# Two copies instead of three in the three-head mix passes of a chain of four cross-attention blocks

**Trace summary.** The page is one execution under the profiler, slowest core; times in us unless marked ns, Lnnn a source line. Parts: engine busy times, 40 slices in busy tenths (PEclk is TensorE's granted clock), DMA queues, the critical chain, the costliest instruction groups (busy, mean ns, idle before and its releaser), DMA issues.

```text
span 1477.7 us, 22985 instructions
## 1 busy us (share of the span) xinstructions
PE 1387.4 (94%) x8827; PEld 1147.8 (78%) x8827; DVE 932.8 (63%) x2180; ACT 670.1 (45%) x1483; POOL 559.6 (38%) x699
## 2 busy tenths in 40 slices
PE   6899989999899999999999999989998999899999
PEld 5777777877688678878787887768876887798778
DVE  4677773177755776486757546776577467737771
ACT  3565665513454354534453442335434634453344
POOL 4245342022731463345235411174137314621561
PEclk8999999999999999999999999999999999999999
DMA  4122322020000000000000000000000000000000
GB/s 96 59 61 80 100 94 93 0 84 5 1 8 21 2 2 15 15 1 8 8 15 1 8 16 15 3 1 8 22 1 1 15 15 1 1 15 15 1 1 15
DMA packets 46729, 34.09 MB, mean 23 GB/s; under 512 B 21980, under 2 KB 45339, under 8 KB 46107
## 3 DMA queue, kind: packets, MB, share of 16 engines
q1 hardware_dynamic: 46571, 32.59, 7.8%
q10 hardware_dynamic: 48, 0.01, 0.0%
HBM read 23.26 MB, written 8.39 MB: 21 GB/s over the span
## 4 chain that ended last, share of the span: by engine, by line
PE 76%; DVE 7%; issue 6%; POOL 5%; ACT 3%; DMA 1%; SPq 0%; ACTq 0%; DVEq 0%; POOLq 0%
PE ps L803 11%; PE ps L795 9%; PE ps L755 8%; PE ps L842 8%; PE ps L851 8%; PE ps L774 7%; PE ps L765 6%; PE ps L727 5%; PE ps L811 5%; PE ps L713 4%; PE ps L945 1%; DVE mx L1247 1%; DVE zt L1222 1%; POOL pr L1497 1%; POOL pr L1511 1%
## 5 line engine op out<-in xcount | busy, mean ns | idle before, releaser
L1472 POOL TENSOR_TENSOR rstd<-mv,halfneg 128x1 f32<-128x1 f32 x192 | 106.6, 557 | 501.8 <-DVE mv L1214 500.7
L1511 POOL TENSOR_TENSOR pr<-mx,pr 128x616 f32<-128x616 f32 x128 | 156.2, 1220 | 212.9 <-DVE mx L1247 212.1
L1066 ACT ACTIVATE pr<-pr 128x616 f32<-128x616 f32 x224 | 159.5, 715 | 155.9 <-POOL pr L1511 89.0
L1070 ACT ACTIVATE pr<-ps 128x512 f32<-128x512 f32 x224 | 132.6, 596 | 184.6 <-PE ps L774 183.6
L803 PEld LDWEIGHTS ps<-vtab,pr 128*128 128x128 f32 (+1 forms) x1280 | 165.6, 192 | 21.8 <-ACT pr L1070 17.7
L803 PE MATMUL ps<-vtab,pr 128*128 128x102 f32 (+2 forms) x1280 | 175.3, 285 | 7.0 <-ACT pr L1070 3.5
L1311 DVE TENSOR_TENSOR xt<-xt,ps 128x256 f32<-128x256 f32 x192 | 80.2, 418 | 157.8 <-PE ps L851 70.3
L774 PE MATMUL ps<-ident,pr 128*128 128x128 f32 (+1 forms) x1120 | 160.0, 276 | 13.5 <-POOL pr L1497 5.9
L774 PEld LDWEIGHTS ps<-ident,pr 128*128 128x128 f32 (+1 forms) x1120 | 125.1, 139 | 43.2 <-ACT pr L1066 14.2
L1045 ACT ACTIVATE tt<-ps 128x256 f32<-128x256 f32 x160 | 61.0, 382 | 202.8 <-PE ps L713 202.5
L795 PE MATMUL ps<-vwo,pr 128*128 128x256 f32 (+1 forms) x640 | 149.5, 382 | 1.1 <-ACT pr L1070 0.8
(11 more groups left out here) (198 smaller groups left out, 2406.4 us busy)
## 6 DMA issues: line engine op xcount, KB each, us to landing
out_dram<-xt SPq DMA_DIRECT2D x64, 128.0 KB, 1.7
xt<-in_x_dram SPq DMA_DIRECT2D x32, 128.0 KB, 2.2
xt<-out_dram SPq DMA_DIRECT2D x32, 128.0 KB, 2.1
fc<-in_L_xattn_fc_w_dram SPq DMA_DIRECT2D x2, 1024.0 KB, 7.5
wk<-in_L_xattn_wkv_dram SPq DMA_DIRECT2D x1, 2048.0 KB, 10.0
front<-in_L_xattn_wkv_dram SPq DMA_DIRECT2D x1, 2048.0 KB, 7.7
wo<-in_L_xattn_wo_dram SPq DMA_DIRECT2D x1, 1024.0 KB, 5.2
kb<-in_L_xattn_wq_dram SPq DMA_DIRECT2D x1, 1024.0 KB, 5.0
```

Source lines behind the costliest of these rows:

```text
L1066: ac(v, v, ACT.Exp, scale=-ATTN[key[0]].scale).then_inc(done["expo"], 1)
L1070: ac(pr[:, run.lane, 0:4 * P], bank(run.lane, 0), ACT.Copy).then_inc(done["pturn_main"], 1)
L1472: p.tensor_tensor(rstd[:, lane:lane + 1], mv[:, lane, 1:2], halfneg[:, :], ALU.pow).then_inc(done["rstd"], 1)
L1511: p.tensor_tensor(p8, mx[:, run.lane, :].unsqueeze(2).to_broadcast([P, HG, KEYS]), p8, ALU.subtract).then_inc(done["below"], 1)
```

**Old kernel.**

- median of 3 runs: 1478.64 us (1478.23 to 1479.79)
- profiled execution: 1479.49 us, span 1477.7 us
- mean granted clock of TensorE: 0.995
- PE busy (matmul): 1387.4 us, 94%
- PEld busy (weight load): 1147.8 us, 78%
- DVE, ACT, POOL busy: 63%, 45%, 38%
- chain that ended last, by engine: PE 76%, DVE 7%, issue 6%, POOL 5%, ACT 3%
- chain, by line: mix L803 11%, L795 9%, L755 8%, L842 8%, L851 8%, L774 7%

**Computes.**

```python
x = _L0_xattn_ref(x, ctx_1024, ...)              # 8 heads of 32, then a state-space scan over the 1024 rows
x = _L1_xattn_ref(x, ctx_1024, ...)              # 16 heads of 64, causal
x = _L2_xattn_ref(x, ctx_1024, ctx_1024, ...)    # 16 heads of 16, mask
x = _L3_xattn_ref(x, ctx_1024, mask, ...)        # 16 heads of 16, mask, then an MLP with GELU

# the core of each block
attn = softmax(einsum('bhqd,bhkd->bhqk', q, k) * scale)
out  = einsum('bhqk,bhkd->bhqd', attn, v)        # the mix
x    = residual + out @ Wo + bo                  # L2 and L3 normalize or go on to the MLP behind it
```

**Modification.** A mix pass of L2 or L3 over three heads reads its 51 columns twice, 102 in all, instead of three times, 153. A pass over two heads still reads its 34 columns three times, also 102. L0 and L1 are not touched.

```diff
-COPIES, WCOPY = 3, 160
+COPIES, WCOPY = (3, 2), 160
...
                         if a is not L0:
-                            dst = o[:, 0:COPIES * WCOPY].rearrange("p (k n) -> p k n", k=COPIES)[:, :, TFIRST[j] * w:(TLAST[j] + 1) * w]
-                            src = src.rearrange("p s d -> p (s d)").unsqueeze(1).to_broadcast([TROWS[j], COPIES, (TLAST[j] + 1 - TFIRST[j]) * w])
+                            heads = TLAST[j] + 1 - TFIRST[j]
+                            n = COPIES[heads - 2]
+                            dst = o[:, 0:n * WCOPY].rearrange("p (k n) -> p k n", k=n)[:, :, TFIRST[j] * w:(TLAST[j] + 1) * w]
+                            src = src.rearrange("p s d -> p (s d)").unsqueeze(1).to_broadcast([TROWS[j], n, heads * w])
                         last = mm(dst, pt, src, start=j == 0, stop=j == TILES - 1, skip_group_check=True)
```

**Predicted.** TensorE was taken to set the pace in the second half, busy 94% of the span. Of 9 to 15 us of its time saved, 10 us were counted as gained, giving 1468.5 us, range 1462 to 1478 us.

**Outcome.** About level: a run takes 0.49% less time than it did.

Over 14 runs each, the kernel before takes 1480.75 us (1478.23 to 1484.03) and the changed one 1473.27 us (1469.97 to 1476.36): a ratio of 0.9951, 95% interval 0.994 to 0.9961. The change makes the kernel faster by 7.5 us. The mix of L2 and L3 is now line L805; the lines behind it have moved by two.

The account below looks back on a forecast made before the run.

Parts of the forecast that it names:

- A matmul of 102 columns takes between 106 and 112 ns, which saves 9 to 15 us: L2/L3 mixes, second half: the equal matmuls take 106 to 112 ns, saving 1,280 x 7 to 12 ns of TensorE's time.
- 85% of it lies on the chain, and 10 us arrive: L2/L3 mixes: 129 of their 151 us lie on the chain that ended last; 10 us gain counted.
- The way to the other side is the clock, with at most a few falls more: Second half: less matmul work may drop the clock to 1.2 GHz, 1.7 us each fall; at most a few expected.
- The rival that I priced at 1487 us: Second half: ten to twelve more clock falls, 1.7 us each, end near 1487 us; chance of slower 0.10.

**Why the prediction was right in sign and size, and where it erred.**

**The main cause.** The change gained 7.5 us because TensorE sets the time in the second half and its 128 mixes became cheaper: one mix, recorded as ten matmuls, went from 1.18 to 1.09 us, and TensorE spent 164.5 us on them instead of 175.3. Giving that time back to TensorE with one unneeded matmul behind each mix, while the mix itself stayed at 1.09 us, brought the kernel to 1479.85 us, ratio 0.9994 (0.9981 to 1.0007) to the kernel before. So the gain is TensorE's time and not an earlier signal to VectorE.

The forecast of 1468.5 us started from 1478.64 us, the median of three runs; over 14 runs the median before is 1480.75 us. Of the 4.8 us by which the time lies above the forecast, about 2.1 are this start and about 2.5 the gain, 7.5 us instead of 10.

**"A matmul of 102 columns takes between 106 and 112 ns, which saves 9 to 15 us": right.** It takes 109 ns (1.09 us for ten), and the mixes' busy time fell by 10.8 us. The reason held in the main: above a level columns cost much more than below it. Taking the same 102 columns of a mix out of its passes over two heads, from 102 columns to 68 each, and leaving 153 in the wide ones, gave 1.16 us a mix and a ratio of 0.9997 (0.9987 to 1.0007). With one copy, 34 or 51 columns, 306 fewer in a mix than after the change, a mix still took 1.04 us, 104 ns for each matmul. So the 102 columns taken out of the wide passes were worth 0.9 ns each (0.09 us), those out of the narrow ones about 0.2 ns (0.02 us, and 0.05 us for 306). The level is thus near 104 ns, and columns below it cost little, but not nothing. That it was a level at all, the prediction had taken from one row, L0's mix with 66 and 99 columns; the one-copy kernel is what shows it. The Trainium skill, on the page "TensorE: Matmul & The Clock Gate", says in "Back-to-back issue gap" that the spacing of matmuls is set by the matmul and its weight load together, and in "LDWEIGHTS (loading the stationary operand)" that a load takes its columns divided by 1.2, in ns. For the 128 columns loaded here that is an estimate of 107 ns; the measured 104 ns from one matmul to the next agree within 3 ns. The trace's own records of these loads last 192 to 193 ns on average and overlap one another, and no run changed the loads: that they set the level is argued, not shown.

**"85% of it lies on the chain, and 10 us arrive": the term that was mis-sized.** The forecast took the mixes' share of the chain for the part of the saving that arrives; it named the waits for the other engines, but took nothing off for them. That share says where the time of before was spent, not what will be waited for once the mixes are shorter. In the stretch that holds the changed mixes, 7.0 us arrived of 10.8, or 65%. TensorE waits 2.3 us longer in all for the other engines, whose work is unchanged. These are many small waits: the largest growths are 0.8 us (transposes waiting for VectorE, 9.7 to 10.5 us), 0.7 us (transposes of the probabilities for ScalarE, 0.8 to 1.5) and 0.6 us (the same for GpSimd, 5.9 to 6.5). Its other matmuls took 1.5 us more; 0.9 us of that lies in the 52 us that begin with the one fall of the clock in this half, which lasted longer (3.4 us of lost clock instead of 1.7; lost clock is each window's length times one minus its granted clock). The remaining 0.5 us of the profiled difference lie ahead of the first changed mix, so they are not the change's. That the longer fall belongs to the change is not shown: over all runs the median granted clock is 0.994 both with the change (14 runs) and before it (21 runs). The variant with the shorter narrow passes also lost 3.4 us of clock at that place, and the one with the time given back none.

**"The way to the other side is the clock, with at most a few falls more": right for this change, and close to an edge.** After the change the clock falls below 1.00 in one stretch of the second half, as before. With the copies taken out altogether, it fell in 18 windows of 6 us, the lost clock was 27.3 us, and the kernel took 1489.76 us, ratio 1.0072 (1.0048 to 1.0096), though each mix at full clock was the cheapest of all, at 1.04 us. So the repeated reads do something that the output doesn't show: with them TensorE stayed at 2.4 GHz through stretches with waits in which, without them, it fell to 1.2 GHz. The rival that I priced at 1487 us, many more falls of the clock from less matmul work, is thus no fancy; it came with all the extra copies gone, not with one of three taken from the wide passes. The same page of the Trainium skill says in "What's actually happening" that the gate sits at half rate by default and that activity releases it. The run with one copy agrees in direction, 0.978 of mean clock against 0.995.

**What to carry to other kernels.**

Before shortening a matmul, find the level under which its columns cost next to nothing, from matmuls of fewer columns in the same trace: only what lies above it saves much, so cut the widest passes and leave those at the level. Columns below it can be worth keeping even if nobody reads them: here the clock fell in 18 windows instead of 2 without them. Cut down to the level, look at the granted clock, and stop there. Don't count on all the TensorE time saved: in this kernel, whose chain is three quarters TensorE, two thirds of it arrived.

**What the runs showed of the hardware.**

The clock can fall at the same busy time. The kernel after the change and the one with one copy differ only in the columns of the mixes of L2 and L3, and from 390 to 396 us TensorE waits at the same places in both (timeline of PE, after the change and then with one copy):

```profile
393.89 0.44 PE L713 MATMUL ps<-ident,zt 128*128 128x128 f32 x2 [0.82 <-DVE zt L1294]
394.71 0.76 PE L774 MATMUL ps<-ident,pr 128*128 128x128 f32 x5 [0.38 <-POOL pr L1499]
```

```profile
393.65 0.44 PE L713 MATMUL ps<-ident,zt 128*128 128x128 f32 x2 [0.82 <-DVE zt L1294]
394.52 0.86 PE L774 MATMUL ps<-ident,pr 128*128 128x128 f32 x5 [0.43 <-POOL pr L1499]
```

It was busy 4.80 of 6 us after the change, and the clock stayed at 1.00; with one copy it was busy 4.75 us, and the clock went to 0.92 and, in the next window, to 0.79. In the kernel before it was busy 4.77 us in the window of the same times, again at 1.00. The three kernels in that order, after, one copy, before:

```profile
390.00:396.00 6.00, 4.80 (x35) 3.64 (x33) 4.65 (x13) 2.46 (x5) 5.39 (x8) 1.00 0.00 0
```

```profile
390.00:396.00 6.00, 4.75 (x31) 3.62 (x30) 4.58 (x13) 2.56 (x5) 5.39 (x8) 0.92 0.00 0
```

```profile
390.00:396.00 6.00, 4.77 (x35) 3.73 (x35) 4.51 (x14) 1.97 (x4) 5.16 (x7) 1.00 0.00 0
```

So a busy share read from the profile didn't foretell the clock here. Few columns don't make a mix cheap at the lower level either: one mix of 34 and 51 columns took 2.19 us there, and 1.20 us at the full clock in the same view (PE's timeline).
